# A rebuilt front: early weights in three groups, token DMAs from ScalarE, late weights behind the states' rows

## The edit

The early weights get three semaphores (`first`, `z`, `xp`) in place of one. The text tokens and all early, `ffn` and `attn` weights are issued by SyncE without waiting for the convolution; the DMAs of the image tokens are issued by ScalarE. The `mlp` weights and the two first experts are issued behind the first rows of the states (after rows 3, 5 and 7). The factor 0.5 is put on `w1n` in place of `win` and the tanh's scale. The softplus goes slab by slab, with a count for each slab in `s_sp`, `s_dt` and `s_u`. In the lists A's `dt` comes ahead of B's `z`, A's first decays ahead of B's `z`, and on VectorE B's `z` stands between A's first scans.

```diff
--- before.py
+++ after.py
@@ -65,7 +65,7 @@
...
            "wgf": (2, HF), "wup": (2, HF), "wdn": (MF, E), "wqk": (2, 2 * E),
            "wv": (2, E), "wo": (MC, E), "mw1": (2, HID), "mw2": (MM, E), "gw": (2, NEXP)}
-LOADS = {"front": ["vec", "ident", "win", "wgate", "wxp", "wdt"],
+LOADS = {"first": ["vec", "ident"], "z": ["win", "wgate"], "xp": ["wxp", "wdt"],
          "ffn": ["wout", "wgf", "wup", "wdn"],
@@ -144,8 +144,8 @@
 ORDER = {
     PE_: in_order(
-        "A.conv B.conv A.tr A.z*3 B.tr A.xp B.z A.dt*3 B.z*2 B.xp A.sum_s*2 B.dt A.sum_s B.dt A.sum_s B.dt "
-        "A.sum_s*12 A.wout*3 B.sum_s*2 A.tr B.sum_s A.gu*2 B.sum_s A.gu*2 B.sum_s*2 A.dn*3 B.sum_s*3 A.tr A.qp*3 "
+        "A.conv B.conv A.tr A.z*3 B.tr A.xp A.dt*3 B.z*2 A.sum_s*2 B.z A.sum_s*2 B.xp A.sum_s*2 B.dt A.sum_s B.dt "
+        "A.sum_s B.dt A.sum_s*8 A.wout*3 B.sum_s*2 A.tr B.sum_s A.gu*2 B.sum_s A.gu*2 B.sum_s*2 A.dn*3 B.sum_s*3 A.tr A.qp*3 "
         "A.v A.qk B.sum_s A.qk*5 B.sum_s A.qk*4 B.sum_s A.qk*2 A.v*2 A.S A.v B.sum_s A.S*2 B.sum_s A.S*5 A.mt "
@@ -154,15 +154,15 @@
...
         "B.b2*3 B.e1*6 B.eo*3 B.e1*6 B.eo*3 B.e1*6 B.eo*6"),
     ACT_: in_order(
-        "A.tr A.z*3 B.tr A.acc A.xp B.z A.dt*3 A.dtend B.z*2 A.dec B.acc A.dec*5 B.xp A.dec B.dt A.dec B.dt*2 "
-        "A.dec B.dtend A.dec*7 B.dec*6 A.tr B.dec A.gu B.dec A.gu B.dec A.gu*2 B.dec*3 A.tr B.dec A.qp*3 B.dec "
+        "A.tr A.z*3 B.tr A.acc A.xp A.dt*3 A.dtend A.dec*3 B.z*3 A.dec B.acc A.dec*2 B.xp A.dec*2 B.dt A.dec B.dt "
+        "A.dec B.dt A.dec B.dtend A.dec*5 B.dec*6 A.tr B.dec A.gu B.dec A.gu B.dec A.gu*2 B.dec*3 A.tr B.dec A.qp*3 B.dec "
         "A.qk A.v A.qk*5 B.dec A.qk*4 B.dec A.qk*2 A.v*3 A.mt*2 A.S2*2 A.w1 A.S2*2 A.w1 A.ctx A.S2*4 B.tr B.gu*4 "
...
         "B.m1*6 A.e1*4 B.tr B.w2 B.gate B.e1*6 B.w2 B.e1*4 B.w1 B.e1*5 B.w1 B.e1*3 B.w2 B.e1*6 B.w2"),
     DVE_: in_order(
-        "A.conv B.conv A.norm A.scale A.x1 B.norm B.x1 B.scale A.z*3 B.z A.dtend B.z*2 A.bx*2 A.rec A.bx A.hc "
-        "A.rec*2 A.hc A.bx A.hc A.rec A.hc A.bx A.rec A.bx A.hc A.rec A.bx A.hc A.rec A.bx A.hc A.rec A.bx A.hc "
+        "A.conv B.conv A.norm A.scale A.x1 B.norm B.x1 B.scale A.z*3 A.dtend A.bx A.rec A.bx A.hc A.rec A.bx A.hc B.z "
+        "A.rec B.z A.bx A.hc B.z A.rec A.hc A.bx A.rec A.bx A.hc A.rec A.bx A.hc A.rec A.bx A.hc A.rec A.bx A.hc "
         "A.rec A.bx A.hc A.rec A.bx A.hc A.rec A.bx A.hc A.rec A.bx A.hc A.rec A.bx A.hc A.rec A.bx A.hc A.rec "
@@ -326,6 +326,10 @@
         def V(name, i=0, rows=128):
             return vec[0:rows, VEC[name][0] + i:VEC[name][0] + i + 1]
+
+
+        def V2(name):
+            return vec[:, VEC[name][0]:VEC[name][0] + VEC[name][1]]
 
@@ -350,8 +354,8 @@
...
         s_xpj, e_xpj = signal("xproj_done", 1), signal("xproj_evac", 1)
         s_dtp, s_dtx = signal("dt_done", MD), signal("dt_and_its_size", 2 * MD)
-        s_sp = signal("softplus_log", 1)
-        s_acc0, s_u = signal("acc_init", MD), signal("u_ready", 1)
+        s_sp, s_dt = signal("softplus_log", MD), signal("dt_ready", MD)
+        s_acc0, s_u = signal("acc_init", MD), signal("u_ready", MD)
         s_ab = signal("abar_ready", S * MD)
@@ -440,23 +444,16 @@
...
             sp.dma_start(convb, dram["cb"]).then_inc(s_pos.sem, 16)
             sp.dma_start(xp[1], dram["patches"][1]).then_inc(s_xp.sem, 16)
-            front = LOADS["front"]
-            for g, (before, between) in enumerate(((front[:0], front[:2]), (front[2:4], front[4:]))):
-                load(before, s_load["front"])
+            for g, stage in enumerate(("first", "xp")):
                 for b in range(GB):
...
                         sp.dma_start(h0n[g][r:r + n, t, :], dram["txt"][GB * g + b, done:done + n, :]
                                      ).then_inc(s_h0[g].sem, 16)
-                load(between, s_load["front"])
-                sp.wait_ge(e_conv.sem, e_conv.at(g))
-                for b in range(GB):
-                    for t, r, n, done in pieces(L * b, NP):
-                        sp.dma_start(h0n[g][r:r + n, t, :], cvs[g][NP * b + done:NP * b + done + n, :]
-                                     ).then_inc(s_h0[g].sem, 16)
-            for stage in ("ffn", "attn", "mlp"):
                 load(LOADS[stage], s_load[stage])
-            expert_weights(0, 0)
-            expert_weights(1, 1)
+                if g == 0:
+                    load(LOADS["z"], s_load["z"])
+            for stage in ("ffn", "attn"):
+                load(LOADS[stage], s_load[stage])
             for g in range(G):
@@ -467,6 +464,13 @@
...
                     sp.dma_start(bc[:, j % NBC, :].rearrange("p (a n) -> p a n", a=2),
                                  state_rows[g, :, j % S, :].partition_broadcast(128)).then_inc(s_bc[j % NBC].sem, 16)
+
+                    if j == NBC - 1:
+                        load(LOADS["mlp"], s_load["mlp"])
+                    elif j == NBC + 1:
+                        expert_weights(0, 0)
+                    elif j == NBC + 3:
+                        expert_weights(1, 1)
             for g in range(G):
@@ -531,7 +535,7 @@
                     src = xa[g] if k in (3, 4) else hn[g]
                     if g == 0 and k == 0:
-                        pe.wait_ge(s_load["front"].sem, 16 * len(LOADS["front"]))
+                        pe.wait_ge(s_load["first"].sem, 16 * len(LOADS["first"]))
                     for t, (t0, rows) in enumerate(TILES):
@@ -549,11 +553,12 @@
...
                     if k == 0:
                         pe.wait_ge(e_tr[0].sem, e_tr[0].at(g))
-                        pe.wait_ge(s_set["front"].sem, 1)
+                        pe.wait_ge(s_load["z"].sem, 16 * len(LOADS["z"]))
                     k2(bank, W["win"], k, hT[g])
...
                 elif kind == "xp":
                     pe.wait_ge(e_z.sem, e_z.at(g))
+                    pe.wait_ge(s_load["xp"].sem, 16 * len(LOADS["xp"]))
                     for kt in range(MD):
@@ -741,7 +746,14 @@
...
                 return nc.scalar.activation(out_, in_, func, **kw)
 
-            act.wait_ge(s_load["front"].sem, 16 * len(LOADS["front"]))
+            for g in range(G):
+
+                act.wait_ge(e_conv.sem, e_conv.at(g))
+                for b in range(GB):
+                    for t, r, n, done in pieces(L * b, NP):
+                        act.dma_start(h0n[g][r:r + n, t, :], cvs[g][NP * b + done:NP * b + done + n, :]
+                                      ).then_inc(s_h0[g].sem, 16)
+            act.wait_ge(s_load["first"].sem, 16 * len(LOADS["first"]))
             A(negA[:], vec[:, VEC["alog"][0]:VEC["alog"][0] + MD * S], ACT.Exp).then_inc(s_negA.sem, 1)
@@ -751,6 +763,8 @@
...
                     scale = {0: "w1n", 1: "wfn", 2: "g1", 4: "g2"}.get(k)
                     bias = {2: "b1", 4: "b2"}.get(k)
+                    if g == 0 and k == 0:
+                        act.wait_ge(s_set["front"].sem, 1)
                     act.wait_ge(s_tr[k].sem, s_tr[k].at(g))
@@ -789,14 +803,14 @@
...
                 elif kind == "z":
                     act.wait_ge(s_zg.sem, s_zg.at(g, k + 1))
-                    A(zu[g][:, k, :], P[:, bank + 1, 0:N], ACT.Tanh, scale=0.5).then_inc(s_tanh.sem, 1)
+                    A(zu[g][:, k, :], P[:, bank + 1, 0:N], ACT.Tanh).then_inc(s_tanh.sem, 1)
                 elif kind == "xp":
...
                     act.wait_ge(s_dtp.sem, s_dtp.at(g, k + 1))
                     if g and k == 0:
-                        act.wait_ge(s_u.sem, s_u.at(g - 1))
+                        act.wait_ge(s_dt.sem, s_dt.at(g - 1))
                     A(dt[g][:, k, :], P[:, bank, 0:N], ACT.Identity, bias=V("bdt", k)).then_inc(s_dtx.sem, 1)
@@ -807,17 +821,21 @@
...
 
                     act.wait_ge(s_dtx.sem, s_dtx.at(g))
-                    chain.link(A(cl, cl, ACT.Exp, scale=-1.0))
-                    A(cl, cl, ACT.Ln, bias=1.0).then_inc(s_sp.sem, 1)
+                    for m in range(MD):
+                        ins = A(cl[:, m, :], cl[:, m, :], ACT.Exp, scale=-1.0)
+                    chain.link(ins)
+                    for m in range(MD):
+                        A(cl[:, m, :], cl[:, m, :], ACT.Ln, bias=1.0).then_inc(s_sp.sem, 1)
                 elif kind == "dec":
                     j = S * g + k
                     if k == 0:
-                        act.wait_ge(s_u.sem, s_u.at(g))
                         act.wait_ge(s_negA.sem, 2)
...
                         act.wait_ge(s_h.sem, j - NABAR + 1)
                     for m in range(MD):
+                        if k == 0:
+                            act.wait_ge(s_dt.sem, s_dt.at(g, m + 1))
                         A(padded(abar[:, j % NABAR, :])[:, m, :, :], tok(dt[g][:, m, :]), ACT.Exp,
@@ -982,16 +1000,16 @@
...
                     dve.wait_ge(s_h0[g].sem, 16 * TOKEN_LOADS)
                     moments(h0n[g], g, 0)
+                    if g == 0:
+
+                        dve.wait_ge(s_load["first"].sem, 16 * len(LOADS["first"]))
```

(24 more changed lines are left out.)

## The computation

```python
h = _L0_tok_ref(x, conv_w, conv_b, pos_table)      # 16x16 patches to 192 values, plus positions
h = jnp.concatenate([h, txt], axis=1)
h = h + _L0_attn_ref(_layernorm(h), ...)
h = h + _L0_ffn_ref(_layernorm(h), ...)            # attention of 12 heads, an MLP, 4 experts of which 2 count
...
# the first stages of _L0_attn_ref, where the change acts
h = rmsnorm(x, w_norm1)
z = h @ W_in.T
z = z * jax.nn.sigmoid(h @ W_gate.T)
xdbl = jnp.einsum('bld,kd->blk', z, W_xproj)
dt_in, Bm, Cm = jnp.split(xdbl, [96, 96 + 16], axis=-1)
dt = jax.nn.softplus(jnp.einsum('blr,dr->bld', dt_in, W_dt) + b_dt)
A = -jnp.exp(A_log)
A_bar = jnp.exp(dt[..., None] * A)                 # 16 states
Bx = (dt * z)[..., None] * Bm[:, :, None, :]
_, h = jax.lax.associative_scan(comb, (A_bar, Bx), axis=1)
y = jnp.einsum('blds,bls->bld', h, Cm) + D_skip * z
x = residual + y @ W_out.T                         # then a gated feed-forward layer
```

## Baseline

| | before |
|---|---|
| time, median of 3 runs | 389.95 us (389.28 to 390.64) |
| profiled execution, its own time | 389.84 us |
| its span on the slowest core (core 4) | 388.1 us |
| spans of the 8 cores | 379.1 to 388.1 us |
| busy share PE / DVE / ACT / POOL | 79% / 65% / 43% / 7% |
| chain that ended last: PE, DVE, issue, DMA, ACT | 47%, 28%, 10%, 7%, 5% |
| VectorE busy, 0 to 40 us | 11.5 us |
| VectorE busy, 80 to 120 us | 38.6 us |

### One profiled run, no edit

How to read it: one execution, slowest core, us unless ns; L and a number is a source line. 1 busy time by engine, 2 the same in 40 slices (tenths; PEclk the granted TensorE clock), 3 DMA queues, 4 the chain that set the end, 5 groups by cost and what they waited for, 6 DMA issues and landing times.

```text
span 388.1 us, 4768 instructions; the slowest of 8 cores (379.1 to 388.1 us)
## 1 busy us (share of the span) xinstructions
PE 307.1 (79%) x1758; PEld 221.4 (57%) x1758; DVE 253.9 (65%) x424; ACT 166.7 (43%) x333; POOL 26.0 (7%) x34
## 2 busy tenths in 40 slices
PE   4488518653577679589587898996899999989997
PEld 4366304221225356255355575674788978878997
DVE  2351369999988999989978556167345411476662
ACT  1016915754141342257026313713757332397660
POOL 0142000000000300200001103002000010200000
PEclk9869866699756899779869899998599999999999
DMA  6699624424341122202000000000024020004220
GB/s 186 190 302 324 148 67 81 87 70 88 72 79 31 52 70 60 60 30 61 0 2 2 2 0 2 0 2 0 0 87 139 2 61 2 1 10 150 67 85 23
DMA packets 15855, 26.13 MB, mean 67 GB/s; under 512 B 1812, under 2 KB 12480, under 8 KB 15832
## 3 DMA queue, kind: packets, MB, share of 16 engines
q1 hardware_dynamic: 15832, 25.82, 25.1%
HBM read 25.12 MB, written 0.51 MB: 66 GB/s over the span
## 4 chain that ended last, share of the span: by engine, by line
PE 47%; DVE 28%; issue 10%; DMA 7%; ACT 5%; SPq 1%; POOL 0%; DVEq 0%; ACTq 0%
DVE ring L1079 12%; PE P L507 12%; PE P L512 5%; PE P L513 4%; DVE ring L1084 4%; PE P L572 4%; DVE ring L1071 3%; DVE mf L1127 2%; DMA state_rows<-xd 2%; DMA bc<-state_rows 2%; PE P L709 2%; PE P L733 2%; PE P L734 2%; PE P L732 2%; PE P L711 2%
## 5 line engine op out<-in xcount | busy, mean ns | idle before, releaser
L572 PE MATMUL P<-ring,ident 128*128 128x423 f32 x128 | 68.0, 664 | 40.4 <-DVE ring L1084 40.4
L742 ACT ACTIVATE abar<-dt,negA 128x282 f32<-128x282 f32 x96 | 43.6, 521 | 67.2 <-DVE ring L1079 55.2
L572 PEld LDWEIGHTS P<-ring,ident 128*128 128x128 f32 x128 | 26.7, 228 | 71.9 <-DVE ring L1084 55.4
L1079 DVE TENSOR_TENSOR_SCAN ring<-abar,ring 128x852 f32<-128x852 f32 x32 | 61.4, 1922 | 0.0
L1071 DVE TENSOR_TENSOR ring<-zu,bc 128x846 f32<-128x846 f32 x32 | 32.6, 1023 | 7.1 <-DMA bc<-state_rows 7.1
L1084 DVE TENSOR_TENSOR ring<-ring,bc 128x846 f32<-128x846 f32 x32 | 33.0, 1031 | 0.1
L742 ACT ACTIVATE ge<-P,vec 128x282 f32<-128x282 f32 x48 | 24.2, 511 | 20.6 <-PE P L713 20.3
L1183 POOL TENSOR_TENSOR sm<-sm,half 128x6 f32<-128x6 f32 (+1 forms) x8 | 10.2, 1280 | 261.1 <-DVE sm L890 143.5
L507 PE MATMUL P<-ew,ge 128*128 128x192 f32 (+1 forms) x144 | 25.3, 329 | 0.1
L507 PEld LDWEIGHTS P<-ew,ge 128*128 128x128 f32 (+1 forms) x144 | 20.3, 161 | 3.6 <-issue 1.0
L1127 DVE TENSOR_REDUCE mf<-P 71x6 f32<-71x846 f32 (+1 forms) x16 | 15.7, 1028 | 9.0 <-PE P L621 9.0
(11 more groups left out here) (186 smaller groups left out, 618.7 us busy)
## 6 DMA issues: line engine op xcount, KB each, us to landing
bc<-state_rows SPq DMA_DIRECT2D x32, 282.0 KB, 3.7
ew<-in_ew SPq DMA_DIRECT2D x6, 768.0 KB, 4.4
ew<-in_ew SPq DMA_DIRECT2D x6, 576.0 KB, 3.9
w_mw<-in_mw SPq DMA_DIRECT2D x1, 768.0 KB
pT<-in_cw SPq DMA_DIRECT2D x2, 288.0 KB, 3.8
w_mw<-in_mw SPq DMA_DIRECT2D x1, 576.0 KB
w_wgf<-in_wgf SPq DMA_DIRECT2D x1, 512.0 KB, 5.0
w_wup<-in_wup SPq DMA_DIRECT2D x1, 512.0 KB, 6.2
```

What stands on the lines that cost most here:

```text
L572: last = mm(P[:, bank + i, 0:YW], ident[:, :], h[:, YW // L * i:YW // L * (i + 1), 1:LP], start=(k == 0), stop=(k == S - 1))
L742: return nc.scalar.activation(out_, in_, func, **kw)
L1079: T.tensor_tensor_scan(v, abar[:, j % NABAR, :], v, 0.0, ALU.mult, ALU.add).then_inc(s_h.sem, 1)
```

## Measured

Faster: a run takes 0.52% less time than it did.

| | before | changed |
|---|---|---|
| time, median of 13 runs each | 390.3 us | 388.6 us |
| ratio of the runs, 95% interval | | 0.9948 (0.9924 to 0.9971) |
| profiled execution, its own time | 389.84 us | 388.74 us |
| its span on the slowest core | 388.1 us (core 4) | 386.9 us (core 2) |
| spans of the 8 cores | 379.1 to 388.1 us | 378.9 to 386.9 us |

The change saves 0.5%, about 2 us, where 8 were forecast.

A forecast was written before the change was run, and what follows sets the result against it. It took a serial front to bound the kernel until the first scan, then VectorE to about 196 us, then TensorE. The sum 10 - 1.35 - 0.3 - 0.5, about 8 us, gave 382.0 us, range 378.0 to 386.5.

The forecast's parts named there:

- the front: The serial stretch up to the first scan, said to bound the kernel; waits removed there should reach the end almost whole.
- the sentence on the other side: Strongest counter-case: rows of steps 4 to 8 and the tokens' DMA both late behind weights, over 8 us, about 391.5 us.
- Own semaphores for the early weights, 1.2 us: Ahead of the transposes: they waited for the last of six early weights; separate semaphores were to remove 1.2 us.
- The write of the states' rows in about 3 us: Before the first scans: with late and expert weights behind the rows, the 9.65 us write should land in about 3 us.
- The softplus chain would end at 40.5 us: Next limit in the front: its last product, at 43.3 us before, should end near 40.5 us with dt earlier, in chunks.
- the 0.3 us that the splitting was to cost: Cost term: splitting the softplus into chunks was to cost some 0.3 us.
- First scan at 41.5, second at 46 to 47 us: VectorE's first scan at about 41.5 instead of 53.1 us, second at 46 to 47 instead of 56.8: 10 us gained.
- B's z between the scans, 1.35 us: Cost term: B's three z products, 0.45 us each, leave VectorE's idle time and stand between scans, 1.35 us.
- Rows of steps 4 to 8 delayed, 0.5 us: Cost term: the moved 4.2 MB of weights share the DMA with these rows, taken as 0.5 us.

## Looking back

### Why the prediction was wrong

The forecast was 382.0 us (378.0 to 386.5), a gain of 8 us; the kernel took 388.6 us against 390.3, a gain of about 2 us.

**The main cause: the image tokens' own transfer came late, because it had to pass among the weights that were now issued early.** The forecast moved the front 1.2 us forward from the row where the normalised tokens had been ready, and so took for granted that the tokens would arrive as before. In the kernel before, SyncE waited for the convolution, and the DMA engines stood idle (share 0.00 from 10 to 11 us on core 7) when the tokens were issued. The change took that wait away; on the same core the tokens met engines that were 86 to 110% busy with weights. VectorE's first moments of group A (the statistics of the layer norm, which need the tokens) started at 19.0 us on average over the eight cores, not 13.7. With SyncE's wait and its issue of the tokens put back, and all the rest of the change kept, the kernel took 381.6 us (0.9766 of the kernel before, 0.9648 to 0.9884, against 0.9948, 0.9924 to 0.9971, for the whole change). With this token path added to a kernel that had only the late weights moved, the time rose from 382.8 to 386.6 us; the ratios of these two (0.9841 and 0.9893) have intervals that overlap, but their traces agree with it, with the moments at 19.3 us instead of 13.5 and the sixth scan 3.6 us later. With ScalarE left to issue the tokens but the 3.0 MB of ffn and attn weights held until they were in, it was 383.9 us (0.9852, 0.9818 to 0.9887); so most of the loss lies in the weights in flight and not in ScalarE's queue. The Trainium skill, "DMA: Bandwidth & Descriptors", section "Issuing engines are not separate DMA queues", says that DMAs from any issuing engine run on the same 16 DMA engines and interleave. The trace agrees: the 320 packets that ScalarE issued for A and B had a queue of their own, and A's tokens still took 7.0 us on core 7, from the issue at 10.28 to the moments at 17.24.

**The forecast named this danger and left it out of its sum.** It stood in the sentence on the other side, next to late rows of the states, with over 8 us for both together; the sum put it at nothing, without a reason. The tokens' lateness alone came true and cost about 7 us; the late rows cost nothing. The trace of the kernel before had a sign of it: a 35 KB write issued into the full DMA engines took 9.65 us.

**Own semaphores for the early weights, 1.2 us: the size fits, the cause is not shown.** From the first moments to the first z product took 12.9 us before and 11.7 us after, on average over the cores. But where the tokens came as late with one semaphore for all six early weights, it took 12.0 us: with tokens this late the weights were no longer what was waited for. With the tokens in time it took 13.3 us with one semaphore and 10.9 us with three; other parts of the change stood between these two kernels, so that the semaphores' own share was not separated.

**The write of the states' rows in about 3 us: right, a little better.** It took 2.0 us on the slowest core, against 9.65. Moving the mlp and expert weights behind the rows, done alone, brought the kernel to 382.8 us, more than the whole change.

**The softplus chain would end at 40.5 us: its length was a little better, its start was wrong.** From the first z product to the product with dt took 15.7 us before and 13.4 us after, on average, 2.2 us less, where the forecast had about 1.6 us beside the 1.2 us of the semaphores. With the tokens in time it ended at 40.2 us on the slowest core; in the changed kernel it ended at 47.5 us. Of the 0.3 us that the splitting was to cost, 0.14 us were seen on VectorE, where the two products took 2.26 instead of 2.12 us on the slowest core.

**First scan at 41.5, second at 46 to 47 us: wrong by the late tokens.** They started at 48.6 and 52.3 us on the slowest core, and at 41.3 and 45.1 us with the token path put back.

**B's z between the scans, 1.35 us: right, but 1.7 us more came with them.** From the first to the sixth scan took 17.9 us on average before and 21.0 us after. Of the difference of 3.0 us, 0.95 is the second `bx` (the input product of the second state), which now comes behind the first scan. The forecast counted its gain at the second scan and did not count that one product less was done by then. The three z are 1.3 us, and the rest, about 0.75, is a wait: the decay of state 3 stands behind B's third z on ScalarE. That wait was 0.65 to 0.69 us on seven cores. On the slowest core, where TensorE was still at 1.2 GHz when it came to that z, VectorE waited 2.5 us in all, which adds to the loss on the core that sets the metric.

**Rows of steps 4 to 8 delayed, 0.5 us: no cost.** They landed later (a median of 5.0 us on the slowest core between 33 and 90 us, against 3.8), and the products that read them never waited.

**The slowest core against the mean.** Over twelve runs of each kernel the mean of the eight spans fell by 2.8 us (385.2 to 382.4) and the slowest span by 1.6 us (388.0 to 386.4). In the changed kernel the slowest core lay 4.05 us above the mean, before 2.85 us. The late tokens and the wait behind B's third z both differ from core to core; how much each makes of this was not separated.

**With the tokens in time the forecast would have looked right, in part by luck.** The 381.6 us of that kernel are close to the 382.0 forecast, but two misses cancel in them: the second scan came at 45.0 us on average, 1 to 2 us earlier than the forecast had it, and from the first to the sixth scan 3.1 us were lost where it counted 1.35.

### What to carry to other kernels

A wait in the queue that issues DMAs can be what keeps the DMA engines free for a small transfer on the critical path; before it is removed, look at the DMA share in the microsecond in which that transfer goes out. Loads that are needed late belong behind the small transfers that are needed soon: that one part gave 6 to 7 us here, and bulk weights put ahead of the small transfer of the tokens, earlier in the same kernel, took most of it back. When a piece of a change is forecast by shifting rows of the old trace, list for each input of that piece what it will now share its engines with. And when a gain is read at one instruction, count what had been done by then before and after.

### What the runs showed of the hardware

- A transfer of 96 KB (the tokens of A) issued from ScalarE's own queue was 7.0 to 8.9 us from its issue to the moments that waited for it, on the eight cores, with weights in flight (250 to 280 GB/s on core 7). In the kernel in which SyncE waited for the convolution but ScalarE issued the tokens, with 768 KB of weights beside them, it was 4.7 to 6.4 us. The Trainium skill, "DMA: Bandwidth & Descriptors", section "Queues, rings and completion order", says that each DMA engine takes turns between its queues packet by packet. No run here looked at single packets.
- With the same wait on SyncE, the moments started at 16.0 us on average with the tokens from ScalarE and at 14.6 us with the tokens from SyncE, ahead of the weights in the same queue; there seven of the eight cores did not wait for the tokens at all. Whether the order in one queue or the start of the weights about 1 us behind the tokens makes the difference was not separated.
- The write of 35 KB to DRAM took 2.0 us in the changed kernel, on a core whose DMA engines were idle from 30 to 39 us, and 9.65 us before, with the engines 99% busy. On the other cores of the changed kernel it took 1.5 to 2.4 us.
